# An attention stage with GpSimd subtracting the small tile's maxima, ScalarE taking its exponentials in one instruction, and a reordered first and last batch

**Profile.** One profiled execution on the slowest core, in us unless ns is written; L12 is line 12 of the kernel. 1 busy time (PEld: TensorE's weight loads), 2 busy tenths in 40 slices (PEclk: granted clock), 3 DMA queues, 4 the chain that ended last, 5 costly groups with the idle time before them and its releaser, 6 DMA issues. The chain is left out here.

```text
span 899.1 us, 14020 instructions
## 1 busy us (share of the span) xinstructions
PE 842.5 (94%) x4816; PEld 696.0 (77%) x4816; DVE 671.9 (75%) x1379; ACT 448.3 (50%) x1110; POOL 384.4 (43%) x275
## 2 busy tenths in 40 slices
PE   4799999997999999999988999999999899999987
PEld 4477777765788888888876888888888778787865
DVE  5766767765755446644479988888899999999876
ACT  3899999994433326333454233333353434344314
POOL 1445455453120000000326666655575666776544
PEclk9999999999999999999999999999999999999999
DMA  8000000000333233333213332222233333131102
GB/s 296 25 25 1 26 1 0 1 1 1 94 105 98 79 103 121 112 119 105 94 70 118 108 120 81 115 95 88 97 117 118 118 117 117 71 118 51 55 1 94
DMA packets 19875, 73.64 MB, mean 82 GB/s; under 512 B 3824, under 2 KB 3824, under 8 KB 15856
## 3 DMA queue, kind: packets, MB, share of 16 engines
q1 hardware_dynamic: 19824, 72.99, 23.5%
HBM read 70.88 MB, written 2.10 MB: 81 GB/s over the span
## 5 line engine op out<-in xcount | busy, mean ns | idle before, releaser
L437 POOL TENSOR_TENSOR a_p<-a_p,a_rinv 128x1024 f32<-128x1024 f32 x64 | 94.7, 1501 | 108.3 <-DVE a_rinv L603 108.3
L177 POOL TENSOR_TENSOR a_wq0l<-a_q_raw,a_wq0h 128x768 fp32r<-128x768 f32 x32 | 63.2, 1988 | 145.2 <-ACT a_wq0h L149 145.2
L476 ACT ACTIVATE a_p<-a_sc,a_nmax 128x256 f32<-128x256 f32 (+1 forms) x256 | 112.9, 453 | 2.6 <-DVE a_nmax L578 2.6
L177 POOL TENSOR_TENSOR a_wq1l<-a_q_raw,a_wq1h 128x768 fp32r<-128x768 f32 x32 | 63.0, 1982 | 58.2 <-ACT a_wq1h L149 58.2
L1058 DVE SCALAR_TENSOR_TENSOR f_gated<-f_th,banks 128x512 f32<-128x512 f32 x28 | 19.2, 687 | 91.2 <-ACT f_th L968 91.2
L578 DVE CUSTOM_DVE_ANT_0 a_sc<-a_ps_s,a_bias 128x256 f32<-128x256 f32 (+1 forms) x256 | 74.4, 346 | 7.5 <-PE a_ps_s L722 7.2
L968 ACT ACTIVATE f_th<-banks 128x512 f32<-128x512 f32 x28 | 16.7, 598 | 111.2 <-PE banks L283 111.2
L1530 DVE TENSOR_TENSOR early<-banks,early 128x1536 f32<-128x1536 f32 (+2 forms) x48 | 58.5, 1219 | 15.1 <-PE banks L283 13.4
L924 POOL TENSOR_TENSOR f_ln_rstd<-f_ln_ve,mhalf 128x2 f32<-128x2 f32 x4 | 2.8, 697 | 142.9 <-DVE f_ln_ve L215 142.9
L1537 DVE TENSOR_REDUCE a_sc<-early 128x12 f32<-128x1536 f32 (+2 forms) x48 | 58.1, 1211 | 0.6
L758 PE MATMUL a_ps_t<-ident,a_p 128*128 128x128 f32 x384 | 55.2, 281 | 2.8 <-ACT a_pt_k L501 2.7
(11 more groups left out here) (317 smaller groups left out, 2769.8 us busy)
## 6 DMA issues: line engine op xcount, KB each, us to landing
a_q_raw<-wqkv SPq DMA_DIRECT2D x15, 1536.0 KB, 6.3
a_p_raw<-wproj SPq DMA_DIRECT2D x16, 1024.0 KB, 4.8
gu_raw<-ffn SPq DMA_DIRECT2D x28, 512.0 KB, 4.1
early<-ffn SPq DMA_DIRECT2D x28, 256.0 KB, 2.7
a_xs<-hidden SPq DMA_DIRECT2D x4, 512.0 KB, 3.5
x<-hidden SPq DMA_DIRECT2D x1, 2048.0 KB, 13.8
out<-x SPq DMA_DIRECT2D x8, 256.0 KB, 2.0
a_q_raw<-wqkv SPq DMA_DIRECT2D x4, 384.0 KB, 3.3
```

What stands on the lines that cost most here:

```text
L177: self.nc.gpsimd.tensor_tensor(self.wq2[e][1][:, kc, :], self.q_raw[:, kc, :], self.wq2[e][0][:, kc, :].bitcast(F32), ALU.subtract).then_i ...
L437: nc.gpsimd.tensor_tensor(p[:, c % 2, :, :], p[:, c % 2, :, :], spread(rinv[:, c % 2, t, :], 2, p.shape[-1]), ALU.mult).then_inc(done, 1)
L476: last = nc.scalar.activation(p[:, c % 2, j, :], s[:, c % 2, j, :], ACT.Exp, scale=-1.0, bias=nmax[:, c % 2, j:j + 1], accum_out=rsum[:, c ...
```

**Starting point.**

- time, median of 3 runs: 901.96 us (901.23 to 905.16)
- the profiled execution: 900.85 us, span 899.1 us
- TensorE busy: 842.5 us (94% of the span)
- VectorE busy: 671.9 us (75%)
- ScalarE busy: 448.3 us (50%)
- GpSimd busy: 384.4 us (43%)

**Computes.**

```python
B, S, HIDDEN, NUM_HEADS, HEAD_DIM = 4, 256, 512, 32, 16     # one key and value head for all 32
q = (x @ Wq).reshape(b, s, NUM_HEADS, HEAD_DIM)
kv = x @ Wkv
k, v = (kv[..., :HEAD_DIM], kv[..., HEAD_DIM:])
scores = einsum('bqhd,bkd->bhqk', q, k) * HEAD_DIM ** -0.5
scores = where(causal, scores + slopes[:, None, None] * (key - query), -inf)
attn = softmax(scores, axis=-1)
out = einsum('bhqk,bkd->bqhd', attn, v).reshape(b, s, h)
x = layernorm(x + out @ Wo)
# then: feed forward, second attention (32 heads of 128), linear layer, each with its layer norm
```

**Patch.** For the small tile, GpSimd now subtracts the four negated maxima in place in one instruction, ScalarE takes one exponential over all four heads without a row sum, and VectorE takes the four row sums with one reduction ahead of the reciprocals. GpSimd multiplies a step's tiles by their reciprocals after the next step's subtraction. The first batch and the last are reordered: the first x tile arrives in two transfers; its high part comes before that of the query weights; half of the query projection stands behind the first scores; most bias rows are made during the first steps; GpSimd makes the low part of Wo; the statistics of the feed-forward's norm and its scaled tiles move from the tail into steps 3 and 5 of the last batch; four parts of the last output projection move from the first tail step into steps 6 and 7; VectorE multiplies the last large tile by its reciprocals. The diff, cut to its core:

```diff
-            sp.dma_start(xs[:], xs_view[0]).then_inc(xs_in, 16)
+            sp.dma_start(xs[:, :, 0:D // 2], xs_view[0][:, :, 0:D // 2]).then_inc(xs_in, 16)
             sp.dma_start(wkv_raw[:], wkv.rearrange("(c p) n -> p c n", p=P)).then_inc(wkv_in, 16)
+            sp.dma_start(xs[:, :, D // 2:D], xs_view[0][:, :, D // 2:D]).then_inc(xs2_in, 16)
...
+            for kc in range(KC):
+                pool.wait_ge(w_hi, NW + kc + 1)
+                nc.gpsimd.tensor_tensor(wo2[1][:, kc, :], wo_raw[:, kc, :], wo2[0][:, kc, :].bitcast(F32),
+                                        ALU.subtract).then_inc(wo_lo, 1)
...
+            def shifted0(g, c):
+                pool.wait_ge(max0, QH * g + QH)
+                nc.gpsimd.tensor_tensor(sc0[:, c % 2, :, :], sc0[:, c % 2, :, :], spread(nmax0[:, c % 2, :], 2, P),
+                                        ALU.subtract).then_inc(shift0, 1)
+
+            def normalised(g, c, parts=((1, p1, norm1), (0, p0, norm0))):
+                pool.wait_ge(rinv_sb, g + 1)
+                for t, p, done in parts:
+                    nc.gpsimd.tensor_tensor(p[:, c % 2, :, :], p[:, c % 2, :, :],
+                                            spread(rinv[:, c % 2, t, :], 2, p.shape[-1]), ALU.mult).then_inc(done, 1)
+
+            def work(b, before, last=False):
                 for c in range(NC0):
-                    pool.wait_ge(rinv_sb, NC0 * b + c + 1)
-                    for t, p, done in ((1, p1, norm1), (0, p0, norm0)):
-                        nc.gpsimd.tensor_tensor(p[:, c % 2, :, :], p[:, c % 2, :, :],
-                                                spread(rinv[:, c % 2, t, :], 2, p.shape[-1]), ALU.mult).then_inc(done, 1)
-                    if before and c == 5:
+                    g = NC0 * b + c
+                    shifted0(g, c)
+                    if before or c > 0:
+                        normalised(g - 1, c - 1 + NC0)
+                    if before and c == 6:
                         power(b - 1)
+                    if last and c == 4:
+                        pool.wait_ge(ms_sb, 1)
+                        nc.gpsimd.tensor_tensor(rms["rstd"][:], rms["ve"][:], sh.mhalf[:].broadcast_to([P, NT // 2]),
+                                                ALU.pow).then_inc(rms_sb, 1)
+                if last:
+                    normalised(g, c, ((0, p0, norm0),))
 
             work(0, False)
-            with pool.Fori(1, S) as b:
+            with pool.Fori(1, S - 1) as b:
                 work(b, True)
-            pool.wait_ge(ms_sb, 1)
-            nc.gpsimd.tensor_tensor(rms["rstd"][:], rms["ve"][:], sh.mhalf[:].broadcast_to([P, NT // 2]),
-                                    ALU.pow).then_inc(rms_sb, 1)
+            work(S - 1, True, True)
...
+            def wo_high(kcs):
+                act.wait_ge(wo_in, 16)
+                for kc in kcs:
+                    nc.scalar.activation(wo2[0][:, kc, :], wo_raw[:, kc, :], ACT.Copy).then_inc(w_hi, 1)
...
-                    if not before and c == 1:
-                        act.wait_ge(wo_in, 16)
-                        nc.scalar.activation(wo2[0][:], wo_raw[:], ACT.Copy).then_inc(w_hi, 1)
...
-                        exponentials(g, c, 0, p0, sc0, nmax0, max0, exp0, before or c >= 2)
+                        if before or c >= 2:
+                            act.wait_ge(pt_ps, 3 * g - 3)
+                        act.wait_ge(shift0, g + 1)
+                        nc.scalar.activation(p0[:, c % 2, :, :], sc0[:, c % 2, :, :], ACT.Exp, scale=-1.0).then_inc(exp0, 1)
+                    if not before and c == 0:
+                        q_high(0, 1)
...
             x_high(0)
+            for i in range(2):
+                act.wait_ge(wq_in[i], 16)
+                nc.scalar.activation(wq2[0][:, 2 * i:2 * i + 2, :], wq_raw[:, 2 * i:2 * i + 2, :], ACT.Copy).then_inc(w_hi, 1)
             act.wait_ge(const, CONSTS)
             k_high(0)
-            for k in range(2):
-                q_high(0, k)
+            wo_high((0, 1))
+            q_high(0, 0)
+            wo_high((2, 3))
             work(0, STEPS, False, True)
...
+            def biases(c):
+                for j in range(QH):
+                    own.step(nc.vector.tensor_scalar_mul(bias[:, QH * c + j, :], distance[:],
+                                                         alibi_slopes(H0)[chunk_head(c, j)]))
...
+                        nc.vector.tensor_reduce(rsum[:, (c - 1) % 2, 0, :], p0[:, (c - 1) % 2, :, :], op=ALU.add,
+                                                axis=AX).then_inc(sum0, 1)
+                        dve.wait_ge(sum0, g)
                         nc.vector.reciprocal(rinv[:, (c - 1) % 2, :, :], rsum[:, (c - 1) % 2, :, :]).then_inc(rinv_sb, 1)
+                    if c == NC0:
+                        dve.wait_ge(rinv_sb, g)
+                        nc.vector.tensor_tensor(p1[:, 1, :, :], p1[:, 1, :, :], spread(rinv[:, 1, 1, :], 2, B),
+                                                ALU.mult).then_inc(norm1_last, 1)
...
-                    if not before and c == 2:
-                        low(4, wo2[1][:], wo_raw[:], wo2[0][:])
...
+                    if not before and c + 3 < NC0:
+                        biases(c + 3)
...
-                    if c == TAIL[0]:
+                    if b == S - 1 and c == 3:
                         mean_squares(nc, own, rms, [sh.x[:, t, :] for t in range(NT // 2)], ms_sb)
-                    if c == TAIL[2]:
+                    if b == S - 1 and c == 5:
...
-            biases(range(H0 // 4))
-            x_low(0)
+            biases(0)
             low(0, wk2[1][:], spread(wkv_raw[:, :, 0:DH0], 2, P // DH0), wk2[0][:])
             low(1, wv2[1][:], spread(wkv_raw[:, :, DH0:], 2, P // DH0), wv2[0][:])
+            x_low(0)
             for i in range(2):
                 low(2 + i, *(x[:, 2 * i:2 * i + 2, :] for x in (wq2[1], wq_raw, wq2[0])))
-            biases(range(H0 // 4, H0 // 2))
+            biases(1)
             k_low(0)
-            biases(range(H0 // 2, H0))
             q_low(0, 0)
+            biases(2)
             own.settle()
-            dve.wait_ge(x_in, 16)
...
+                if n == 0 and isinstance(g, int) and g == S * NC0 - 1:
+                    pe.wait_ge(norm1_last, 1)
...
-            TAIL_SHARES = {TAIL[0]: ((0, 0), (1, 0), (0, 1), (1, 1)), TAIL[1]: ((0, 2), (1, 2))}
+            LAST_SHARES = {6: ((0, 0), (1, 0)), 7: ((0, 1), (1, 1)), TAIL[1]: ((0, 2), (1, 2))}
...
-            pe.wait_ge(xt_lo, 2)
             pe.wait_ge(w_lo, 2)
             k_transposed(0)
-            pe.wait_ge(w_lo, NW - 1)
-            for k in range(2):
-                q_transposed(0, k)
+            pe.wait_ge(w_lo, NW)
+            q_transposed(0, 0)
             first_scores(0)
+            q_transposed(0, 1)
```

More of the change, by code:

```diff
@@ L339, in attention0 @@
         const = sem("const")
-        w_hi, w_lo = sem("w_hi"), sem("w_lo")
+        w_hi, w_lo, wo_lo, xs2_in = sem("w_hi"), sem("w_lo"), sem("wo_lo"), sem("xs2_in")
         xt_ps, xt_hi, xt_lo = sem("xt_ps"), sem("xt_hi"), sem("xt_lo")
@@ L345, in attention0 @@
         s1_ps, s0_ps = sem("s1_ps"), sem("s0_ps")
-        max1, max0 = sem("max1"), sem("max0")
+        max1, max0, shift0, sum0 = sem("max1"), sem("max0"), sem("shift0"), sem("sum0")
         exp1, exp0 = sem("exp1"), sem("exp0")
@@ L351, in attention0 @@
         wo_ps, res_sb, var_sb, rstd_sb = sem("wo_ps"), sem("res_sb"), sem("var_sb"), sem("rstd_sb")
-        ms_sb, rms_sb = sem("ms_sb"), sem("rms_sb")
+        ms_sb, rms_sb, norm1_last = sem("ms_sb"), sem("rms_sb"), sem("norm1_last")
         dve_own = sem("dve_own")
@@ L356, in attention0 @@
         CONSTS = 11
-        NW = 5
+        NW = 4
         STEPS, TAIL = range(NC0), range(NC0, NC0 + 3)
@@ L431, in power @@
                                         ALU.pow).then_inc(rstd_sb, 1)
-            def work(b, before):
-                for c in range(NC0):
-                    pool.wait_ge(rinv_sb, NC0 * b + c + 1)
-                    for t, p, done in ((1, p1, norm1), (0, p0, norm0)):
-                        nc.gpsimd.tensor_tensor(p[:, c % 2, :, :], p[:, c % 2, :, :],
-                                                spread(rinv[:, c % 2, t, :], 2, p.shape[-1]), ALU.mult).then_inc(done, 1)
-                    if before and c == 5:
-                        power(b - 1)
+            def shifted0(g, c):
[8 more added lines that the diff above has]
+            def work(b, before, last=False):
+                for c in range(NC0):
+                    g = NC0 * b + c
[3 more added lines that the diff above has]
+                    if before and c == 6:
+                        power(b - 1)
+                    if last and c == 4:
[4 more added lines that the diff above has]
+                    normalised(g, c, ((0, p0, norm0),))
             work(0, False)
-            with pool.Fori(1, S) as b:
+            with pool.Fori(1, S - 1) as b:
                 work(b, True)
-            pool.wait_ge(ms_sb, 1)
```

(25 more changed lines are left out.)

**Effect.** The edit cost 2.4% of the run time.

The changed kernel takes 924.92 us (924.12 to 926.29), the kernel before 903.56 us in the same comparison: ratio 1.0238, 95% interval 1.0214 to 1.0262. It is slower by 21.4 us.

A forecast was written before the change was run, and what follows sets the result against it. The prediction took TensorE as the limit in the middle batches, with ScalarE nearly full beside it. Gains of 2 (middle batches), 6 (first and last), 6 (start) and 4 (tail) sum to 18 us, so 884 us, range 872 to 896.

The forecast's parts named there:

- both still fit into 5 us: Middle of first attention: GpSimd at about 4.0 us a step and VectorE's added 0.6 us reduction fit the 5 us step.
- Middle batches: Two middle batches of the first attention: TensorE stays the limit, so only 1 us gained from each, 2 together.
- First and last batch: Fewer projections for TensorE there, so ScalarE's relief counts, less the longer chain from maximum to exponential: 3 us gained each.
- Start: Before the first scores: bias rows and half the query projection move behind them, x's high part comes sooner: about 6 us.
- Tail: After the last reciprocal: VectorE multiplies the large tile, statistics moved and projections done earlier, so transposes wait less: 4 us.
- The way to end slower that was named: Recurrence from max to next max exceeds the 5 us step, 0.8 us in 32 steps: about 918 us; slower, chance 0.06.

**Why the prediction was wrong.**

The forecast was 884 us, 872 to 896; measured were 924.92 against 903.56.

**Main cause.** Moving the small tile's softmax from ScalarE to GpSimd and VectorE took 27.2 us of busy time from ScalarE and turned VectorE, which works in order, into the limit wherever it has other work: from 40 to 60 us it is busy 19.50 of 20 us, before 13.82. Three costs meet there: VectorE's instructions between SBUF operands wait until GpSimd's instructions end, and GpSimd now works 3.9 us a step instead of 2.9; VectorE's sum stands ahead of the reciprocal; and GpSimd's subtraction stands ahead of the exponential. With the bias rows on ScalarE, the sum over a constant of 8 columns and the subtraction over 8 columns, the kernel took 905.88 us, 19.0 of the 21.4 us back; singly they gave back 5.0, 4.6 and 4.1, each uncertain by some 4 us. The small tile's change alone, in the old order of the batches, took 921.32 us; the reorder alone 900.12.

**The step that failed: GpSimd and VectorE "both still fit into 5 us", the length of an average step.** It added 1.0 us a step to GpSimd and 0.6 to VectorE and compared the busy times with those 5 us. The prices were near (1.04 and 0.68 us measured). But it asked only how long each engine is busy, not which of VectorE's instructions cannot run while GpSimd does. Four bias rows (the distances scaled for four heads) took 3.89 us instead of 0.89 in a step of the first batch, and a layer norm's two additions of two elements 2.43 instead of 0.78 us.

**Middle batches.** Forecast: 1 us gained in each, TensorE staying the limit. That TensorE is the limit was right for the steps without other work: the first four steps of the second batch took 20.2 us after and 20.5 before. The gain there was 0.3 us, and the step that holds the layer norm cost 2.4 us more, 1.65 by waiting and 0.72 by the sum: each batch lost 3.2 us.

**First and last batch.** Forecast: 3 us gained in each by ScalarE's relief. In the first, four steps alone lost 10.9 us. With the bias rows moved to ScalarE they fell from 31.27 to 22.44 us, still not below the 20.40 of before; with all three costs out they took 18.57. The last batch lost 7.5 us: the steps with the feed-forward's statistics and scaled tiles grew by 3.9 and 3.0 us and the one with the norm by 2.4. The four scaled tiles took 3.76 us there, 1.67 in the kernel with only the small tile changed, where they stand in the tail beside an idle GpSimd, and 1.67 also in the last batch with the reorder alone. Work taken out of a tail is not free in a step in which its engine is the limit.

**Start.** Forecast: 6 us. The first scores came 7.7 us sooner, so the mechanism held, but 3.0 us were left at the first reciprocal. Four bias rows took 3.00 us ahead of the first maximum, while GpSimd made the low part of Wo, which was one of the change's own moves; so the first maximum came 3.0 us after the first scores instead of 1.4. Another 3.1 us went between it and the first reciprocal, where four more bias rows (1.76 us), an idle VectorE waiting for ScalarE's part of the query (0.76) and the sum (0.72) now stand.

**Tail** (from the last reciprocal to the feed-forward). Forecast: 4 us shorter; it became 1.3 longer. With the reorder alone it was 2.3 shorter, so that mechanism is real, if smaller: the last step's transposes began 3.0 us after the reciprocal, at a granted clock of 1.00. Before, they began 5.0 us after it, behind projections on which TensorE was busy from 210 us on, not only behind GpSimd's multiplication. In the changed kernel TensorE was busy 1.26 of the 5 us ahead of 230 us and worked from 230 to 240 us at a granted clock of 0.52, mostly the lower of its two levels.

**The way to end slower that was named**, a loop from maximum through subtraction, exponential, sum and reciprocal that adds 0.8 us to each of 32 steps, had the right sign and came within 7 us of the time (918 us), but by luck, as its mechanism was not what happened: four steps of a middle batch took no longer than before. The loss sits in few steps: four of the first batch, those with a norm and two of the last batch.

**What to carry to other kernels.**

Before moving work to GpSimd, list the VectorE instructions that read or write only SBUF and will run beside it; the busy share of either engine does not tell. Maxima from PSUM (346 ns before, 347 after) and reductions over one operand (681) kept their length here, additions of two SBUF operands and scaled copies did not. A nearly full engine that is relieved gains nothing where another is full beside it: in a stretch of the middle batches ScalarE went from 18.78 to 15.20 of 20 us, with TensorE at 20.00 and then 19.10, and the batches did not shorten. When a kernel has several such costs on one in-order engine, take them out together as well as singly, and add up the gains stretch by stretch: here the singles' times made 13.7 us of 19.0, but in the steps where the loss sits they added up, and the excess lay mostly at the start and in the tail, where TensorE's clock differed between the executions.

**What the runs showed of the hardware.**

A VectorE instruction's length can be almost all waiting, and the profile counts it as busy: an addition of two elements a partition has lengths of 0.15, 0.63 and 1.43 us, and the end of a long one falls on the end of a GpSimd instruction (the large multiplication from 114.96 us takes 1.90, and the addition ends at 116.88). GpSimd hardly suffers in return: its two multiplications took 2.99 instead of 2.89 us around four bias rows. VectorE's sum took 681 ns, with GpSimd at work all along beside it (at 84.06 us) or idle (at 112.17). The Trainium skill, "SBUF — State Buffer", "Who interferes with whom", says of `tensor_reduce` on this chip that it never contends; the trace agrees.
